# Two single-head attentions: half of the context batches loaded feature by feature from DRAM

**Profile.** The page is one execution under the profiler, slowest core; times in us unless marked ns, Lnnn a source line. Parts: engine busy times, 40 slices in busy tenths (PEclk is TensorE's granted clock), DMA queues, the critical chain, the costliest instruction groups (busy, mean ns, idle before and its releaser), DMA issues. The chain is left out here.

```text
span 3449.2 us, 92273 instructions
## 1 busy us (share of the span) xinstructions
PE 2982.3 (86%) x37027; PEld 2106.0 (61%) x37027; DVE 1996.2 (58%) x3687; ACT 1331.7 (39%) x2517; POOL 466.8 (14%) x738
## 2 busy tenths in 40 slices
PE   6779998988699997999987859698988979987999
PEld 3357774434377785777755427363574647765887
DVE  3656665946555554888846659563342545545666
ACT  2446663123254442555524420240351333423333
POOL 2223431010000001333313420000000000000000
PEclk8889999987799998999997979798989989998999
DMA  2021112300121102111100003140001520002332
GB/s 74 2 69 51 51 53 83 129 29 15 27 69 43 49 25 56 46 43 46 43 10 16 2 6 117 64 146 7 28 1 43 173 71 1 1 1 74 110 129 98
DMA packets 125843, 181.22 MB, mean 53 GB/s; under 512 B 19666, under 2 KB 94738, under 8 KB 121490
## 3 DMA queue, kind: packets, MB, share of 16 engines
q1 hardware_dynamic: 125620, 178.02, 16.7%
HBM read 171.21 MB, written 4.68 MB: 51 GB/s over the span
## 5 line engine op out<-in xcount | busy, mean ns | idle before, releaser
L117 PE MATMUL banks<-x_high,w_high 128*128 128x512 f32 x800 | 319.4, 399 | 38.7 <-DVEq L2059 12.8
L272 POOL TENSOR_TENSOR diag<-sb_ident,rstd 128x512 f32<-128x512 f32 x68 | 70.8, 1041 | 1892.8 <-DVE rstd L309 1892.8
L117 PE MATMUL banks<-x_high,w_low 128*128 128x512 f32 x800 | 315.2, 394 | 0.0
L117 PE MATMUL banks<-x_low,w_high 128*128 128x512 f32 x800 | 315.1, 394 | 0.0
L108 DVE TENSOR_TENSOR h_low<-h,h_high 128x512 fp32r<-128x512 f32 x232 | 159.7, 692 | 187.0 <-ACT h L1985 109.4
L232 ACT ACTIVATE sq<-cen 128x1024 f32<-128x1024 f32 x68 | 71.9, 1057 | 424.9 <-DVE cen L279 424.9
L117 PEld LDWEIGHTS banks<-x_high,w_high 128*128 128x128 f32 x800 | 152.2, 190 | 89.4 <-issue 18.0
L117 PE MATMUL banks<-ctx_high,w_high 128*128 128x258 f32 x512 | 159.1, 311 | 35.9 <-DVE pt L1431 18.2
L117 PEld LDWEIGHTS banks<-x_high,w_low 128*128 128x128 f32 x800 | 152.1, 190 | 33.1
L117 PEld LDWEIGHTS banks<-x_low,w_high 128*128 128x128 f32 x800 | 152.5, 191 | 29.0
L1283 PE MATMUL banks<-sb_ident,p 128*128 128x128 f32 x1024 | 140.4, 281 | 33.1 <-DVE k_t L1392 17.5
(11 more groups left out here) (451 smaller groups left out, 7165.8 us busy)
## 6 DMA issues: line engine op xcount, KB each, us to landing
ctx<-in_ctx_t SPq DMA_DIRECT2D x128, 257.0 KB, 2.7
rows<-in_ctx SPq DMA_DIRECT2D x32, 1024.0 KB
gate<-scratch_gates SPq DMA_DIRECT2D x36, 512.0 KB, 4.1
gate<-scratch_gates SPq DMA_DIRECT2D x16, 1024.0 KB
w<-in_L_ffn_Wgu SPq DMA_DIRECT2D x36, 256.0 KB, 2.7
w<-in_L_ffn_w SPq DMA_DIRECT2D x16, 512.0 KB, 5.5
q<-in_L_ffn_up_weights SPq DMA_DIRECT2D x7, 1024.0 KB, 4.6
q<-in_L_ffn_down_weights SPq DMA_DIRECT2D x7, 1024.0 KB, 4.6
```

Source lines behind the costliest of these rows:

```text
L117: ins = pe.matmul(to, w, x, start=(n == 0), stop=(n == last))
L272: nc.gpsimd.tensor_tensor(diag[:, t % 2, :, :], bcast(core.ident[:, :], 4), bcast(rstd[:, 4 * t:4 * t + 4], P, 2), ALU.mult).then_inc(diag ...
```

**Starting point.**

| | before |
|---|---|
| median of three runs | 3455.43 us (3450.46 to 3456.03) |
| profiled execution, its time | 3451.22 us |
| profiled execution, its span | 3449.2 us |
| PE busy | 2982.3 us (86%) |
| DVE, ACT, POOL busy | 1996.2, 1331.7, 466.8 us |
| DMA, mean over the span | 53 GB/s |
| layer 2 stage, 2215 to 2332 us | PE 105.34 us busy, granted clock 0.92, DMA share 0.43, 145 GB/s |
| layer 3 stage, 2659 to 2788 us | PE 116.93 us busy, granted clock 0.88, DMA share 0.45, 148 GB/s |
| steady part of it, 2705 to 2767 us | PE 62.00 us busy, granted clock 1.00, DMA share 0.58, 192 GB/s |

**Reference program.**

```python
# layer 2
Sim = (encoder_hc @ w1)[:, :, None] + (decoder_hq @ w2)[:, None, :] \
      + jnp.einsum('bid,bjd->bij', encoder_hc * w3, decoder_hq) + b_sim[0]
A = jax.nn.softmax(Sim, axis=2)
hq_hat = jnp.einsum('bij,bjd->bid', A, decoder_hq)
# layer 3
Q = q_in @ Wq.T + bq
K = k_in @ Wk.T + bk
V = v_in @ Wv.T + bv
att = jnp.einsum('bsd,btd->bst', Q, K) * scale
att = att + beta_risk * phi_risk + beta_prio * phi_prio - beta_impl * phi_impl
w = jax.nn.softmax(att, axis=-1)
out = jnp.einsum('bst,btd->bsd', w, V)
```

**Patch.** Items 2, 3 and 4 of before become one: batches 0 and 1 are turned as before, batches 2 and 3 are loaded feature by feature from `ctx_t` into their place in the same tile, and their last column comes with them. The scores of batches 2 and 3 read every second column of the loaded tile, so that the result has the same order as the others, and take the last column in a product of its own. One load of 257 KB for each of the two batches is issued behind the rows of its group, once the scores of two groups before are done.

```diff
--- before.py
+++ after.py
@@ -1448,14 +1448,14 @@
             loop(dve, batch)
-def cross_single(core, q, out, ctx_rows, row_w, row_src, row_bias, phi=None, phi_w=None, tops=None, product=None):
+def cross_single(core, q, out, ctx_rows, ctx_t, row_w, row_src, row_bias, phi=None, phi_w=None, tops=None, product=None):
     nc = core.nc
-    CONST, DEEP, ITEMS = BLK - 1, 4, 5
+    CONST, DEEP, ITEMS = BLK - 1, 4, 3
     with ExitStack() as mem:
         def sb(name, *shape, n=2):
             return [mem.enter_context(nc.sbuf_tensor(f"{name}{j}_{core.turn}", list(shape), F32)) for j in range(n)]
@@ -1465,13 +1465,14 @@
         s, p, pt = sb("s", P, M), sb("p", P, M), sb("pt", P, 3, P)
         p_last, om = sb("p_last", P, 4), sb("om", P, D)
         top, neg, total, inv, const = (sb(n, P, 1) for n in ("top", "neg", "total", "inv", "const"))
-        (block, rows_in0, rows_in1, rows_in2, rows_in3, phi_in0, phi_in1, ctx_made, ctx_act, ctx_dve, scores_ready,
+        (block, ready_in0, ready_in1, rows_in0, rows_in1, rows_in2, rows_in3, phi_in0, phi_in1, ctx_made, ctx_act, ctx_dve, scores_ready,
          const_ready, summed, topped, negated, exped, inverted, normed, p_turned, pt_ready, result_ready, om_ready,
          out_ready, out_taken) = mem.enter_context(
-            phase(core, "rows_in0", "rows_in1", "rows_in2", "rows_in3", "phi_in0", "phi_in1", "ctx_made", "ctx_act",
+            phase(core, "ready_in0", "ready_in1", "rows_in0", "rows_in1", "rows_in2", "rows_in3", "phi_in0", "phi_in1", "ctx_made", "ctx_act",
                   "ctx_dve", "scores_ready", "const_ready", "summed", "topped", "negated", "exped", "inverted",
                   "normed", "p_turned", "pt_ready", "result_ready", "om_ready", "out_ready", "out_taken"))
         rows_in, phi_in = [rows_in0, rows_in1, rows_in2, rows_in3], [phi_in0, phi_in1]
+        ready_in = [ready_in0, ready_in1]
         banks = core.banks8
         def tokens(g, b=None):
@@ -1496,6 +1497,11 @@
                              .rearrange("b (p c) f -> p b c f", c=2)).then_inc(rows_in[g % DEEP], 16)
                 sp.dma_start(last_sb[g % DEEP][:, :], ctx_rows[4 * g:4 * g + 4, 2 * P, :])\
                   .then_inc(rows_in[g % DEEP], 16)
+                if g >= 2:
+                    sp.wait_ge(scores_ready, START + g - 1)
+                for b in range(2, 4):
+                    sp.dma_start(ctx_sb[g % 2][:, b, :, :], ctx_t[4 * g + b, :, :].rearrange("(k p) m -> p k m", p=P))\
+                      .then_inc(ready_in[g % 2], 16)
                 if phi is not None:
                     if g >= 2:
                         sp.wait_ge(summed, START + g - 1)
@@ -1507,13 +1513,14 @@
                 if n == 0:
                     pe.wait_ge(rows_in[g % DEEP], START + 32 * (g // DEEP + 1))
+                m = ITEMS * g + n
+                if m >= 2:
+                    if n == 1:
+                        pe.wait_ge(ctx_dve, START + g)
+                    else:
+                        pe.wait_ge(ctx_act, START + 2 * g + (n - 1 if n else 0))
+                to = banks[:, item_bank(g, n), :]
                 if n < 2:
-                    if g >= 1:
-                        pe.wait_ge(ctx_dve, START + 2 * (g - 1) + n + 1)
-                else:
-                    pe.wait_ge(ctx_act, START + 3 * g + n - 1)
-                to = banks[:, item_bank(g, n), :]
-                if n < 4:
                     for k in range(KC):
                         for c in range(2):
                             ins = pe.transpose(to[:, k * D + c * P:k * D + (c + 1) * P],
@@ -1526,17 +1533,27 @@
             def scores(g):
                 j = g % 2
-                pe.wait_ge(ctx_act, START + 3 * g + 3)
-                pe.wait_ge(ctx_dve, START + 2 * g + 2)
+                pe.wait_ge(ctx_act, START + 2 * g + 2)
+                pe.wait_ge(ctx_dve, START + g + 1)
+                pe.wait_ge(ready_in[j], START + 32 * (g // 2 + 1))
                 if g >= 2:
                     pe.wait_ge(summed, START + g - 1)
                 for k in range(KC):
                     pe.matmul(banks[:, j, CONST:CONST + 1], row_src[:, k, tokens(g)], row_w[:, k:k + 1],
                               start=(k == 0), stop=(k == KC - 1))
                 for k in range(KC):
-                    for b in range(4):
-                        ins = pe.matmul(banks[32 * b:32 * b + 32, j, 0:M], q[:, k, tokens(g, b)],
-                                        ctx_sb[j][:, b, k, :], start=(k == 0), stop=(k == KC - 1))
+                    for b in range(2):
+                        pe.matmul(banks[32 * b:32 * b + 32, j, 0:M], q[:, k, tokens(g, b)], ctx_sb[j][:, b, k, :],
+                                  start=(k == 0), stop=(k == KC - 1))
+                for k in range(KC):
+                    for b in range(2, 4):
+                        pe.matmul(banks[32 * b:32 * b + 32, j, 0:2 * P].rearrange("p (c n) -> p c n", c=2),
+                                  q[:, k, tokens(g, b)], ctx_sb[j][:, b, k, 0:2 * P].rearrange("p (n c) -> p c n", c=2),
+                                  start=(k == 0), stop=(k == KC - 1))
+                for k in range(KC):
+                    for b in range(2, 4):
+                        ins = pe.matmul(banks[32 * b:32 * b + 32, j, 2 * P:M], q[:, k, tokens(g, b)],
+                                        ctx_sb[j][:, b, k, 2 * P:M], start=(k == 0), stop=(k == KC - 1))
                 ins.then_inc(scores_ready, 1)
             def turn(g):
@@ -1580,15 +1597,13 @@
                 more, following = g + 2 < NG, g + 1 < NG
                 if more:
                     item(g + 2, 0)
-                    item(g + 2, 1)
                 result(g)
                 if more:
-                    item(g + 2, 2)
-                    item(g + 2, 3)
+                    item(g + 2, 1)
                 if following:
                     turn(g + 1)
                 if more:
-                    item(g + 2, 4)
+                    item(g + 2, 2)
                 output(g)
                 if more:
                     scores(g + 2)
@@ -1616,10 +1631,10 @@
                 nc.scalar.copy(pt[j][:, 0:2, :], banks[:, 2 + j, 0:2 * P].rearrange("p (c w) -> p c w", c=2))
                 nc.scalar.copy(pt[j][0:4, 2, :], banks[0:4, 2 + j, 2 * P:3 * P]).then_inc(pt_ready, 1)
-            for n in range(3):
+            for n in range(2):
                 item(0, n)
             exps(0)
-            for n in range(3):
+            for n in range(2):
                 item(1, n)
             turned(0)
             for g in range(NG):
@@ -1630,20 +1645,15 @@
                     exps(g + 1)
                 if more:
                     item(g + 2, 1)
-                    item(g + 2, 2)
                 if following:
                     turned(g + 1)
         @block.vector
         def _(dve):
             def items(g):
-                dve.wait_ge(ctx_made, START + ITEMS * g + 4)
-                nc.vector.tensor_copy(ctx_sb[g % 2][:, 3, :, 0:2 * P],
-                                      banks[:, item_bank(g, 3), :].rearrange("p (k m) -> p k m", k=KC))\
-                  .then_inc(ctx_dve, 1)
-                dve.wait_ge(ctx_made, START + ITEMS * g + 5)
-                nc.vector.tensor_copy(ctx_sb[g % 2][:, :, :, 2 * P].rearrange("p b k -> p k b"),
-                                      banks[:, item_bank(g, 4), 0:4 * KC].rearrange("p (k b) -> p k b", k=KC))\
+                dve.wait_ge(ctx_made, START + ITEMS * g + 3)
+                nc.vector.tensor_copy(ctx_sb[g % 2][:, 0:2, :, 2 * P].rearrange("p b k -> p k b"),
+                                      banks[:, item_bank(g, 2), 0:4 * KC].rearrange("p (k b) -> p k b", k=KC)[:, :, 0:2])\
                   .then_inc(ctx_dve, 1)
             def scored(g):
@@ -3385,7 +3395,7 @@
     elementwise(core, *[lambda k=k: nc.vector.tensor_scalar(q[:, k, :], xn[:, k, :], w_sim[:, 4 + k:5 + k],
                                                             w_sim[:, 2 + k:3 + k], ALU.mult, ALU.add)
                         for k in range(KC)])
-    cross_single(core, q, hat, d["ctx"], w_sim, xn, b_sim[:, 0:1], tops=tops, product=xn)
+    cross_single(core, q, hat, d["ctx"], d["ctx_t"], w_sim, xn, b_sim[:, 0:1], tops=tops, product=xn)
     context_mean(core, xn, tops, mixed)
     linear(core, wqv, (xn, hat, q, mixed), core.x, bias=bqv, kind="residual", kc=8)
@@ -3429,7 +3439,7 @@
                 lambda: nc.vector.tensor_tensor(phi_w[:, :], betas[:, 0:1], betas[:, 1:2], ALU.add),
                 lambda: nc.vector.tensor_tensor(phi_w[:, :], phi_w[:, :], betas[:, 2:3], ALU.subtract))
     linear(core, wk, q, qk)
-    cross_single(core, qk, o, d["ctx"], bk, q, zero[:, 0:1], phi=d["fside"], phi_w=phi_w[:, 0:1])
+    cross_single(core, qk, o, d["ctx"], d["ctx_t"], bk, q, zero[:, 0:1], phi=d["fside"], phi_w=phi_w[:, 0:1])
     linear(core, wv, o, core.x, bias=bv, kind="residual")
```

**Estimate beforehand.** TensorE's fixed-order queue and the softmax chain were taken to bound both stages. Layer 2 about 1 us less and layer 3 about 5 us more were summed as +3 us, giving 3458 us, range 3446 to 3472.

**After the run.** Run time went down by 0.56%.

The changed kernel took 3433.51 us, the median of four runs (3427.22 to 3438.73), against 3454.79 us before (four runs, 3450.46 to 3456.03). The ratio is 0.9944, with a 95% interval of 0.9927 to 0.996: faster by 0.56%, about 21 us by the medians. The forecast was 3458 us, and 3446 to 3472 as its range.

What follows compares the result with a forecast made beforehand.

Steps and rivals of the forecast that it cites:

- what bounds the stages: Attentions of layers 2 and 3: TensorE never idle, order fixed; its queue and the softmax chain set 6.16 and 6.33 us a group.
- the term removed: Transposes of two of four context items: eight fewer on TensorE, 0.93 us off each group.
- the growth of the scores: Score matmuls in each group: 0.85 us longer than the 1.00 us of before.
- The first term: Scores: batches 0 and 1 before 2 and 3, so two of four column groups at work, 0.65 us more.
- The second term: Scores: eight added instructions of one column, 0.2 us more a group.
- the softmax chain in layer 3: Weights' turn waits for p_last, 3.05 us after the items; TensorE stands half a microsecond, group 6.6 to 6.7 us.
- the loads: DMA loads rise by 0.53 MB a group, share from 0.58 to about 0.83, which fits.
- The strongest way to the other side: Column groups overlap across pairs: scores grow 0.3 us, 3443 us; faster by over 0.2% was given 0.22.
- The start of the stages: Slower start of both stages at half clock: gains about what it loses.

**Why the prediction was wrong.**

**The main cause of the result.** TensorE set the pace of the steady groups, and the change took more from its queue than it added. In a steady group of layer 2 the two places of the transposes went from 1.02 and 0.82 us to 0.59 and 0.39, together 0.86 less. The scores grew from 1.00 to 1.19 us. The wait before the product of one column that opens them got 0.07 us shorter (0.41 to 0.34 us from the output's weight load to its own). That makes 0.74 us, and 6.16 us became 5.41. With the transposes put back alone, done twice on the same data, a group took 6.28 us, while a copy put back on ScalarE (0.60 us) and one on VectorE (0.42 us) left it at 5.41 us and the kernel at 3429.68 us. So the gain is TensorE's time and not the freed copies. By the count of the prediction, 16 groups in each layer, it is 16 x 0.75 = 12.0 us and 16 x 0.49 = 7.8 us, of the 21 us between the medians. The two stages became 13.7 and 10.0 us shorter in the profiled executions. Of that, 9.7 and 4.7 us lie between the output of the first group and that of the last, and 4.0 and 4.8 before the output of the first group, where the granted clock changes between its levels; the last 0.5 in layer 3 lies behind the last output.

**Right, but for one wait: what bounds the stages.** I had read that TensorE is never idle there and that its order is fixed, so that a group costs what its queue costs. That the copies are off the path, 0.59 us on ScalarE and 0.69 on VectorE, holds in layer 2. In layer 3 TensorE's weight loads waited 0.18 us in each group of the kernel before for ScalarE to empty a bank; with the transposes put back and two copies fewer, a group there took 6.28 us, 0.05 less than the 6.33 of before, though its scores cost more. In the changed kernel this makes no difference, because p_last (the last of the softmax's results that the turn of the weights needs) ends later.

**Right: the term removed.** 0.93 us a group was forecast for eight transposes; 0.86 was measured.

**Wrong, and the step that turned the sign: the growth of the scores.** I put it at 0.85 us: 0.65 because batches 0 and 1 come first and 2 and 3 behind them, so that only two of four column groups would be at work, and 0.2 for the eight instructions of one column. Measured: 0.19 in all. The first term was nothing. It supposed that an instruction waiting for its column group holds up those behind it for others, so that two of the four groups stand. The timeline of the changed kernel refutes that: in TensorE's program all eight instructions of batches 0 and 1 stand ahead of the eight of batches 2 and 3, but a matmul of the second pair starts at 2276.31 us and one of the first at 2276.52. With the four instructions of each batch in a row in the kernel before, the worst order by my supposition, the scores took 1.02 us, not the 2.8 that it gives, and the kernel 3455.4 us, 1.0006 of before. The second term was right in size: with one contiguous product for each batch the group fell from 5.41 to 5.22 us, so the split costs 0.19. Up to 0.05 of it may be the reading with a step of two, which the term didn't name; no run parts the two. With 0.19 for 0.85, my own sum gives 6.16 - 0.93 + 0.19 = 5.42 us for layer 2, against 5.41 measured.

The Trainium skill (TensorE: Matmul & The Clock Gate, Part 3: Packing small matmuls) says that matmuls start and end in the order of the program, strictly. This trace disagrees on the starts of matmuls in different column groups, with 2276.31 ahead of 2276.52, and the trace decides; the ends of matmuls are modelled in it, so on those it says nothing. The Trainium skill (TensorEngine Tiling (Array Packing), Key Properties) also says that tiles operate independently and can run their weight loads and matmuls in parallel; with that the trace agrees, at 1.02 us for sixteen instructions.

**Right in mechanism: the softmax chain in layer 3.** I said that the turn of the weights could not start before p_last, 3.05 us after the items, and that TensorE would stand half a microsecond. p_last ended 3.03 us after them (2705.09 to 2708.12), and TensorE's weight loads waited 0.46 us for it. From items to turn it went from 3.64 to 3.09 us. The forecast of 6.6 to 6.7 us a group was wrong through the scores again: without the 0.66 us that they didn't grow it is 5.9 to 6.0, against 5.84 measured. This is why layer 3 gained 0.49 us a group and layer 2 gained 0.75.

**Right: the loads.** 0.83 was forecast for the DMA share of layer 3, and 0.86 measured, with no steady wait of TensorE for a load.

**The range.** The terms of the sum give +4 us (about 5 in layer 3, less 1 in layer 2) and not the +3 that I wrote, a slip that decides nothing. The strongest way to the other side had been named, an overlap across the pairs with the scores 0.3 us longer, at 3443 us. I gave it too little weight, and the range ended above where the time fell; and the scores grew by less still, 0.19. With the measured 0.75 and 0.49 us a group its sum would have been 3455 - 16 x 1.24 = 3435 us.

**The start of the stages.** I had said that it gains about what it loses. In the profiled executions the stages gained 1.7 us in layer 2 and 2.2 in layer 3 beyond 16 times the gain of a steady group. That part depends on when the granted clock reaches its upper level for good, and it differs between kernels that do the same work there. The kernel that turned its items twice from the fifth group on, with 12 x (0.87 + 0.44) = 15.7 us more to do than the change, came out at 0.9972 of before and so 10 us above the change, not 15.7. How the start shares in the 21 us beyond these two profiled executions stays open.

**What to carry to other kernels.**

Before pricing an order of small matmuls, see in the trace whether column groups hold each other up: here four batches on four column groups took 1.00 us in alternation, 1.02 one after the other, so the order was as good as free, and what cost was the split of the products, 0.19 us. Where TensorE's queue is full, count what leaves it and what enters it, and then look for the chain that becomes next: in layer 3 that was the softmax, for which TensorE then stood 0.46 us in each group. A load from DRAM in the layout wanted can replace transposes while the DMA share has room, here from 0.58 to 0.86.

**What the runs showed of the hardware that I had not expected.**

- Matmuls for different column groups don't start in program order, and even four in a row for each group leave all four at work (1.02 us for sixteen instructions of 257 columns; each is shown as 0.38 to 0.41 us long).
- With more work on TensorE at the start of a stage, the stage came out shorter. With sixteen transposes more in the first two groups of each stage, nothing else changed, the granted clock reached its upper level, 2.4 GHz, with the second group and stayed, where the change alone fell back to 0.57 of it for a stretch of 6 us. The stages were 2.9 and 3.0 us shorter and the kernel took 3425.31 us, 0.9914 of before (0.9889 to 0.9939). The two executions show what the clock did. That the added work brought it about isn't shown: the intervals of the two kernels overlap, and a kernel with no transposes added, whose scores alone were changed back to one product a batch, also kept the upper level in layer 2, where the change fell back behind a stretch of nearly the same activity (PE busy for 2.27 and 2.22 of 3.4 us). The Trainium skill (TensorE: Matmul & The Clock Gate, Part 1) says that the throttled clock is the default and activity releases it; the stretches agree in so far as the clock rose only once TensorE was at work, but what made it fall back or stay they don't tell.
- A 128x512 copy took 0.42 us on VectorE out of on-chip memory, and 0.69 out of PSUM.
